# Two of eight gate multiplies a slot moved from VectorE to GpSimd, and an earlier residual

## The chip, the cores and the metric

One core of a Trainium2 chip runs the whole program. The metric is the device time of one launch in microseconds, as the median of several runs; the profile is one further execution.

## What is computed

The input x has 8 sequences of 1024 tokens with 128 features, in float32. Three layers follow each other, each added to x: half of a feed-forward block, an attention-like mixing, and half of the same feed-forward block again, each on layer-normalised rows.

```python
x = x + 0.5 * ffn(layernorm(x))
x = x + attn(layernorm(x))
x = x + 0.5 * ffn(layernorm(x))

def ffn(h):                       # peer: product-key experts, plus a small MLP
    q   = (h @ w_queries.T)       # 2 sides, 4 heads
    sim = q . keys                # 128 keys a side and head
    sx, ix = top_k(sim[0], 8); sy, iy = top_k(sim[1], 8)
    scores, pos = top_k(sx[:, None] + sy[None, :], 8)
    indices = (ix * 128 + iy)[pos]                # of 2048 experts
    ew  = silu(h . down_embed[indices]) * softmax(scores)
    return silu(h @ w_gate.T) * (h @ w_up.T) @ w_down.T + sum(ew * up_embed[indices])

def attn(h):
    q, k, v = split(rms_norm(h) @ w_qkv.T)        # q, k are rms-normalised too
    w = exp(k); y = sigmoid(q) * cumsum(w * v) / (cumsum(w) + 1e-6)
    u, g = split(y @ w_swiglu.T)
    return (u * silu(g)) @ w_out.T
```

## The kernel before

**Slots.** The 8192 tokens are 16 blocks of 4 tiles of 128 tokens. A block goes through the feed-forward layer twice, and each pass of a block is a slot: 32 slots, n = 0 to 31, in an order that starts with ten first passes and then alternates second and first ones. Five engines each run the same `body(n, ...)` for every slot, in an order of operations written out by hand, and meet through counting semaphores. The mixing layer of a block m is spread over later slots in five stages; `mixed(n, stage)` gives the blocks that have this stage in slot n. Because a block starts in two of three slots, the slots of the middle repeat in threes.

**The experts of a tile.** All 2048 experts are computed densely: `experts_down(n, t)` multiplies tile t with all of down_embed into banks of `stream`, and ScalarE's `take_down` writes silu of it to `sg[:, t % 2]`, 16 x 128 values in a partition. Which experts a token uses, and with what weight, comes as a product of two small one-hot tensors: `gates(n, t)` on TensorE multiplies `hot_b` (VectorE's `one_hot(n, t)`, L1128, 128x4096 in f16) with `vbd` (VectorE's `weigh_hot`, L1111, moved to its place by a DMA of the SP queue) into PSUM's `gate[:, h]`, in two halves h = 0, 1. VectorE's `weigh(n, t, h)` (L1138) then multiplies the half of `sg` with the half of `gate`, in place, 128x1024 values, and counts `sg_d`; eight of them in a slot. `experts_up(n, t)` (L522) waits for both halves and adds up into `acc`. `gates(n, t + 1)` half h waits for `weigh(n, t, h)`, since it overwrites the same half of `gate`.

**The ranking.** In the same slot VectorE finds the keys of the next slot: `best_x`, `best_y` (MAX8, L975, L980), `where_x`, `where_y` (FIND_INDEX8, L989, L993) tile by tile, then the pair sums in `pairs` (L999, L1002), `rank_pairs` (16 MAX8 and 16 FIND_INDEX8, L1012 to L1019), `pick_first`, `pick_second`, `halve`, `join`, `coordinates`, `to_slots` (L1090), `first_hot`, `weigh_hot` and `one_hot(n + 1, 0)`. `one_hot(n + 1, 1)` opens the next body. The marks of the slots in this text are the ends of `one_hot(n, 1)`.

**PSUM.** `stream` has three banks, given out in one written order (`stream_uses`): TensorE waits in `empty(...)` until the engine that reads a bank's last tenant is done. Tenants are sims, down, mlp (all emptied by ScalarE), "turn" (`take_turned`), "zt" (`take_z`, L703), "yt" (`take_y`, L751), "o" (`mix_out` on TensorE, L466, emptied by VectorE's `mix_residual`, L1160, which adds attention's output to x).

**ScalarE's order in a slot.** `take_residual(n - 1)`, `take_y` (stage 4), `take_sims(n + 1, 2)`, `take_down(n, 1)`, `take_gate` (stage 4), `take_sims(n + 1, 3)` (which waits for `where_y(n + 1, 1)`), `statistics(n + 2)`, `take_down(n, 2)`, `mix_statistics` (stage 0), `normalise(n + 2)`, `take_down(n, 3)`, `take_turned`, `mix_rows` (stage 0), the softmax's exponential between two table loads with `exponentials` (stage 1) between, `take_offset`, `take_z` (stage 0), `take_sims(n + 2, 0)`, `take_down(n + 1, 0)`, `take_mlp` (L614, L616: `act_g` and `act_u`), `take_sims(n + 2, 1)`, `store_twice` (L620), `take_qkv`, `mean_squares` (stage 0).

**GpSimd's order.** `residual(n - 1)` (L922), the MLP's product `act_g * act_u` (L932, 128x1024), `weigh_values` and `prefixes` (stage 2, L893, L903), `divisors` (stage 3, L911 to L916), `deviation`, `qk_scales`, `mix_scales` (L874), `low_part`. Waits on `hot_d`, VectorE's count of one_hots, keep the longer pieces behind `one_hot(n, 1)`, `one_hot(n, 2)` and `one_hot(n, 3)`. `act_u` is free once L932 is done, until the `take_mlp` of the next slot.

The stages of mixing in the three kinds of slot of the middle: slot 15 has stages 1, 2 and 4; slot 16 has 0, 2 and 3; slot 17 has 0, 1, 3 and 4.

Of the kernel before, what the change touches and what calls it, by code (L numbers as in the profile page):

```python
# [27 lines left out]
TPB = 4  # L28
# [3 lines left out]
NA = 16  # L32
# [11 lines left out]
def emit(nc, x, w_qkv_t, w_swiglu_t, w_out_t, w_queries, keys_t, down_t, up, w_gu_t, w_down_t, out):  # L44
# [6 lines left out]
    with ExitStack() as ctx:  # L51
# [125 lines left out]
        sg_d = sem("sg_d")  # L177
        up_mm = sem("up_mm")
# [75 lines left out]
        def totalled(n):  # L254

            return [m // 2 for m in mixed(n, 2) if m % 2]

# [106 lines left out]
        tail = x_t  # L364
        bclamp = bits[:].rearrange("p r c -> p (r c)").bitcast(F32)
# [37 lines left out]
        def _(pe):  # L403
# [96 lines left out]
            def gates(n, t):  # L500

                if t < 2:
                    pe.wait_ge(vbd_in if t else vbd0_in, 64 * (n + 1))
                pe.wait_ge(hot_d, 4 * n + t + 1)
                for h in range(2):
                    wait(pe, sg_d, 8 * n + 2 * t + h - 1)
                    for i in range(16):
                        g = 16 * h + i
                        o = gate[:, h, i // 8, (i % 8) * 64:(i % 8 + 1) * 64]
                        for part in range(2):  # L510
                            mm = pe.matmul(o, hot_b[:, t % 2, g, :],  # L511
                                           vbd[:, t, :, g, part, :],
                                           start=(part == 0), stop=(part == 1))
                    mm.then_inc(g_mm, 1)

            def experts_up(n, t, odd):
# [3 lines left out]
                pe.wait_ge(sg_d, 8 * n + 2 * t + 2)  # L520
# [68 lines left out]
        def _(act):  # L589
# [17 lines left out]
            def take_mlp(m, odd):  # L607
                wait(act, up_mm, 4 * (m - 1))
                wait(act, mlp_d, m)
                for j in range(4):  # L610
                    act.wait_ge(mlp_mm, 4 * m + j + 1)
                    o = bank("mlp", m, j)
                    if j < 2:
                        act.activation(act_g[:, odd, j, :], o, ACT.Silu).then_inc(mlp_out, 1)  # L614
                    else:
                        act.copy(act_u[:, j - 2, :], o).then_inc(mlp_out, 1)  # L616

# [140 lines left out]
            def body(n, cur, nxt, second, odd):  # L758
# [13 lines left out]
                for m in mixed(n, 4):  # L772
                    take_gate(m)
                if second and n > -2:
                    rows_there(n + 2)
# [7 lines left out]
                for m in mixed(n, 0):  # L783
                    mix_statistics(m)
                if second and n > -2:
                    normalise(n + 2)
# [45 lines left out]
        def _(pool):  # L832
# [85 lines left out]

            def residual(n):
# [4 lines left out]
            def body(n, cur, nxt, second, odd):  # L924
# [14 lines left out]
                if cur:  # L939
                    pool.wait_ge(hot_d, 4 * n + 3)  # L940
                if second and n > -2:
                    deviation(n + 2)
                for m in mixed(n, 3):
                    if m % 2:
                        divisors(m)
                for m in mixed(n, 1):
                    qk_scales(m)
                if cur:
                    pool.wait_ge(hot_d, 4 * n + 4)
                for m in mixed(n, 0):  # L950
                    mix_scales(m)
# [10 lines left out]
        def _(dve):  # L962
# [169 lines left out]
            def weigh(n, t, h):  # L1132
# [3 lines left out]
                s = sg[:, t % 2].rearrange("p a (q g) -> p a q g", q=Q)[:, :, :, h * GR // 2:(h + 1) * GR // 2]  # L1136
                g = gate[:, h].rearrange("p c f -> p (c f)").rearrange("p (g q a) -> p a q g", q=Q, a=NA)
                dve.tensor_tensor(s, s, g, ALU.mult).then_inc(sg_d, 1)  # L1138
# [23 lines left out]
            def body(n, cur, nxt, second, odd):  # L1162
# [39 lines left out]
                if cur:  # L1202
# [3 lines left out]
                    weigh(n, 1, 1)  # L1206
# [25 lines left out]
                if cur:  # L1232
                    weigh(n, 2, 1)
                elif nxt:
# [5 lines left out]
                if nxt:  # L1240
                    rank_pairs(n + 1)
                    pick_first(n + 1)
                if cur:
                    weigh(n, 3, 0)
                for m in mixed(n, 4):
                    mix_residual(m)
# [82 lines left out]
```

## Time and profile before

| | |
|---|---|
| median of 3 runs | 1619.04 us (1618.84 to 1619.55) |
| the profiled execution | 1620.48 us, of which span 1618.7 us |
| TensorE (PE) busy | 1502.7 us, 93% |
| VectorE (DVE) busy | 1556.8 us, 96%, 5996 instructions |
| ScalarE (ACT) busy | 1088.4 us, 67% |
| GpSimd (POOL) busy | 417.2 us, 26%, 359 instructions |
| L1138, the gate multiplies | 256, 304.8 us, 1206 ns each |
| L1128, the one_hots | 128, 301.2 us, 2373 ns each |
| granted TensorE clock, mean | 0.989 |

Busy time is the time in which at least one instruction of an engine is under way; consecutive instructions of an engine overlap a little, so the length of one is more than the time by which it pushes the next back. A busy share of 96% is a mean over all slots, and the first 58.7 us are preparation, when no slot is complete.

### The profile page before, as it was taken

How to read it: one execution, taken by the hardware profiler on the slowest of the kernel's cores; microseconds unless marked ns; L12 is line 12 of the kernel's file. 1: busy time of each engine (PE TensorE's matmuls, PEld its weight loads, DVE VectorE, ACT ScalarE, POOL GpSimd, SP SyncE). 2: the span in 40 equal slices, each digit the busy share in tenths (PEclk: the TensorE clock that was granted, in tenths of full speed). 3: DMA queues.
4: the chain of work that ended last, by engine and by line, in shares of the span. 5: the costliest groups of instructions: out<-in, count | busy, mean ns of one | idle time of the engine just before them, and what ended most of it. 6: DMA issues, size and time to landing. Idle time of an engine off the chain costs nothing. (4 is left out here: it accounts for less than half of the span.)

```text
span 1618.7 us, 53235 instructions
## 1 busy us (share of the span) xinstructions
PE 1502.7 (93%) x20960; PEld 1325.7 (82%) x20960; DVE 1556.8 (96%) x5996; ACT 1088.4 (67%) x2964; POOL 417.2 (26%) x359
## 2 busy tenths in 40 slices
PE   2999999999999999999999999999999998989997
PEld 1788888988888888888788888788887887878887
DVE  5999999999999999999999999999999999999994
ACT  5567867766876678676758766686777755555641
POOL 3011223323222421243213324212422142211001
PEclk8999999999999999999999999999999999999999
DMA  5111101111101111011110111101111001111011
GB/s 182 28 28 28 28 4 27 29 28 28 28 2 28 28 35 28 2 35 28 34 28 4 33 28 34 28 5 32 28 34 34 22 15 34 34 35 34 12 29 37
DMA packets 26154, 48.51 MB, mean 30 GB/s; under 512 B 4528, under 2 KB 5680, under 8 KB 25776
## 3 DMA queue, kind: packets, MB, share of 16 engines
q1 hardware_dynamic: 25904, 45.11, 10.7%
q8 instruction: 165, 2.70, 0.7%
q14 instruction: 85, 0.70, 0.2%
HBM read 7.34 MB, written 4.19 MB: 7 GB/s over the span
## 5 line engine op out<-in xcount | busy, mean ns | idle before, releaser
L522 PE MATMUL acc<-upw,sg 128*128 128x128 f32 x4096 | 484.6, 277 | 0.0
L522 PEld LDWEIGHTS acc<-upw,sg 128*128 128x128 f32 x4096 | 470.0, 192 | 2.6
L604 ACT ACTIVATE sg<-stream 128x512 f32<-128x512 f32 x512 | 305.9, 598 | 171.5 <-PE stream L489 147.0
L487 PE MATMUL stream<-xs,down 128*128 128x128 f16 x2048 | 353.6, 220 | 36.7 <-ACT flipped L751 15.5
L488 PE MATMUL stream<-xs,down 128*128 128x128 f16 x2048 | 353.2, 220 | 0.0
L489 PE MATMUL stream<-xs,down 128*128 128x128 f16 x2048 | 353.1, 220 | 0.0
L1138 DVE TENSOR_TENSOR sg<-sg,gate 128x1024 f32<-128x1024 f32 x256 | 304.8, 1206 | 26.1 <-PE gate L511 26.1
L511 PEld LDWEIGHTS gate<-vbd,hot_b 128*128 128x128 f16 x8192 | 258.8, 99 | 63.0 <-DMA vbd<-vw 43.9
L511 PE MATMUL gate<-vbd,hot_b 128*128 128x64 f16 x8192 | 270.0, 194 | 37.0 <-DMA vbd<-vw 27.1
L1128 DVE TENSOR_TENSOR hot_b<-iota_b,b 128x4096 f16<-128x4096 f16 x128 | 301.2, 2373 | 0.0
L487 PEld LDWEIGHTS stream<-xs,down 128*128 128x128 f16 x2048 | 201.7, 98 | 56.8 <-ACT flipped L751 22.3
L922 POOL TENSOR_TENSOR x_all<-x_all,x_t 128x512 f32<-128x512 f32 x32 | 40.7, 1272 | 779.8 <-DVE hot_b L1128 750.7
L488 PEld LDWEIGHTS stream<-xs,down 128*128 128x128 f16 x2048 | 201.7, 98 | 4.2 <-issue 0.3
L489 PEld LDWEIGHTS stream<-xs,down 128*128 128x128 f16 x2048 | 201.6, 98 | 0.0
L596 ACT COPY cand_x<-stream 128x64 f32<-128x64 f32 x128 | 27.5, 215 | 238.3 <-DVE idx_y L993 209.3
L598 ACT COPY sim<-stream 128x512 f32<-128x512 f32 x256 | 139.0, 599 | 1.6 <-PE stream L477 1.5
L993 DVE FIND_INDEX8 idx_y<-top_y,sim 128x8 uint16<-128x128 f32 x512 | 136.8, 282 | 0.0
L975 DVE MAX8 cand_x<-sim 128x8 f32<-128x128 f32 x512 | 110.4, 275 | 4.8 <-issue 4.8
L475 PE MATMUL stream<-keyw,xs 128*128 128x512 f16 x256 | 98.7, 385 | 16.2 <-DVE x_all L1160 9.3
L980 DVE MAX8 top_y<-sim 128x8 f32<-128x128 f32 x512 | 109.5, 274 | 0.0
L476 PE MATMUL stream<-keyw,xs 128*128 128x512 f16 x256 | 98.5, 385 | 0.0
L477 PE MATMUL stream<-keyw,xs 128*128 128x512 f16 x256 | 98.4, 384 | 0.0
(141 smaller groups left out, 2626.6 us busy)
## 6 DMA issues: line engine op xcount, KB each, us to landing
vbd<-vw SPq DMA_DIRECT2D x128, 192.0 KB, 3.6
vbd<-vw SPq DMA_DIRECT2D x128, 64.0 KB, 2.0
out<-x_all SPq DMA_DIRECT2D x16, 256.0 KB, 2.1
x_all<-x SPq DMA_DIRECT2D x1, 3584.0 KB, 12.6
sg<-down_t SPq DMA_DIRECT2D x1, 1024.0 KB, 6.7
x_all<-x SPq DMA_DIRECT2D x1, 512.0 KB, 3.5
sg<-w_gu_t SPq DMA_DIRECT2D x1, 256.0 KB, 4.3
w_qkv<-w_qkv_t SPq DMA_DIRECT2D x1, 192.0 KB, 3.8
```

Of the source, the lines that this page charges most:

```text
L487: pe.matmul(o, down[:, 0, e], xs[:, odd, 0, tok], start=True, stop=False)
L488: pe.matmul(o, down[:, 0, e], xs[:, odd, 1, tok], start=False, stop=False)
L489: mm = pe.matmul(o, down[:, 1, e], xs[:, odd, 0, tok], start=False, stop=True)
L511: mm = pe.matmul(o, hot_b[:, t % 2, g, :], vbd[:, t, :, g, part, :], start=(part == 0), stop=(part == 1))
L522: pe.matmul(acc[:, t, :], sg[:, t % 2, a, :], upw[:, a, :], start=(a == 0), stop=False)
L598: act.copy(sim[:, t % 2, j * 512:(j + 1) * 512], keys).then_inc(sim_out, 1)
L604: act.activation(sg[:, t % 2, 4 * j:4 * j + 4, :].rearrange("p a t -> p (a t)"), bank(f"down {t}", m, j), ACT.Silu).then_inc(dn_out, 1)
L975: dve.max(cand_x[:, t * H + h, NA:], keys_x(t)[h]).then_inc(top_d, 1)
L980: dve.max(top_y[:, t * H + h, :], keys_y(t)[h]).then_inc(top_d, 1)
L993: dve.max_index(idx_y[:, t * H + h, :], top_y[:, t * H + h, :], keys_y(t)[h]).then_inc(top_d, 1)
L1128: dve.tensor_tensor(by_pair(hot_b[:, t % 2]), by_pair(iota_b[:, None, :].broadcast_to([P, GR, P])), b_2[:, odd, t * GR:(t + 1) * GR, None, ...
L1138: dve.tensor_tensor(s, s, g, ALU.mult).then_inc(sg_d, 1)
```

## The change

In each slot, the second halves of tiles 1 and 2 (`LENT`) are no longer weighed by VectorE. ScalarE copies that half of the gates from PSUM to SBUF, in the order in which `sg` needs it, into `act_u`, which is idle by then (`lend_gate`), and GpSimd multiplies the half of `sg` with the copy (`weigh_lent`). TensorE's next `gates` waits for the copy in place of the weigh, and `experts_up` waits for GpSimd's multiply as well. `take_mlp` waits for it too, since it overwrites `act_u`. On ScalarE the copies stand ahead of `rows_there` and ahead of `normalise`; on GpSimd the multiplies stand behind the waits for `one_hot(n, 2)` and `one_hot(n, 3)`, and `deviation`, `mix_scales`, `qk_scales` and the odd `divisors` are in another order behind them. On VectorE `mix_residual` stands right behind `rank_pairs`, ahead of `pick_first` and `weigh(n, 3, 0)`, where it stood behind both.

```diff
+        LENT = (1, 2)
+        KEPT = [(t, h) for t in range(TPB) for h in range(2) if not (h and t in LENT)]
...
+        def weighed(n, t, h):
+            return len(KEPT) * n + KEPT.index((t, h)) + 1
...
+        def lent(n, t):
+            return len(LENT) * n + LENT.index(t) + 1
...
+        def permuted(h):
+            return gate[:, h].rearrange("p c f -> p (c f)").rearrange("p (g q a) -> p a q g", q=Q, a=NA)
...
+        lent_gate = act_u[:].rearrange("p c t -> p (c t)").rearrange("p (a q g) -> p a q g", a=NA, q=Q)
...
     tensor: gates(n, t)
-                    wait(pe, sg_d, 8 * n + 2 * t + h - 1)
+                    owner, u = (n, t - 1) if t else (n - 1, TPB - 1)
+                    if owner >= 0 and (u, h) in KEPT:
+                        pe.wait_ge(sg_d, weighed(owner, u, h))
+                    elif owner >= 0:
+                        pe.wait_ge(gate_out, lent(owner, u))
...
     tensor: experts_up(n, t)
-                pe.wait_ge(sg_d, 8 * n + 2 * t + 2)
+                pe.wait_ge(sg_d, weighed(n, t, 0 if t in LENT else 1))
+                if t in LENT:
+                    pe.wait_ge(half_d, lent(n, t))
...
     scalar: take_mlp(m)
+                wait(act, half_d, len(LENT) * m)
...
+            def lend_gate(n, t):
+                act.wait_ge(g_mm, 8 * n + 2 * t + 2)
+                act.wait_ge(mlp_d, n + 1)
+                wait(act, half_d, lent(n, t) - 1)
+                act.copy(lent_gate, permuted(1)).then_inc(gate_out, 1)
...
     scalar: body
                 for m in mixed(n, 4):
                     take_gate(m)
+                if cur:
+                    lend_gate(n, 1)
                 if second and n > -2:
                     rows_there(n + 2)
...
                 for m in mixed(n, 0):
                     mix_statistics(m)
+                if cur:
+                    lend_gate(n, 2)
                 if second and n > -2:
                     normalise(n + 2)
...
+            def weigh_lent(n, t):
+                pool.wait_ge(gate_out, lent(n, t))
+                pool.wait_ge(dn_out, 16 * n + 4 * t + 4)
+                pool.tensor_tensor(half_of(t, 1), half_of(t, 1), lent_gate, ALU.mult).then_inc(half_d, 1)
...
     gpsimd: body
                 if cur:
                     pool.wait_ge(hot_d, 4 * n + 3)
+                    weigh_lent(n, 1)
                 if second and n > -2:
                     deviation(n + 2)
+                if cur:
+                    pool.wait_ge(hot_d, 4 * n + 4)
+                    weigh_lent(n, 2)
+                for m in mixed(n, 0):
+                    mix_scales(m)
+                for m in mixed(n, 1):
+                    qk_scales(m)
                 for m in mixed(n, 3):
                     if m % 2:
                         divisors(m)
-                for m in mixed(n, 1):
-                    qk_scales(m)
-                if cur:
-                    pool.wait_ge(hot_d, 4 * n + 4)
-                for m in mixed(n, 0):
-                    mix_scales(m)
...
     vector: body
                     weigh(n, 1, 0)
                     if nxt:
                         best_there(n + 1, 2)
-                    weigh(n, 1, 1)
...
-                if cur:
-                    weigh(n, 2, 1)
-                elif nxt:
+                if nxt and not cur:
                     wait_apart(dve, tail_d, at(n + 1, "pairs_b"))
...
                 if nxt:
                     rank_pairs(n + 1)
-                    pick_first(n + 1)
-                if cur:
-                    weigh(n, 3, 0)
                 for m in mixed(n, 4):
                     mix_residual(m)
+                if nxt:
+                    pick_first(n + 1)
+                if cur:
+                    weigh(n, 3, 0)
```

## Rows read from the trace of the kernel before

**Rows 1.** Stretches: length; busy PE, PEld, DVE, ACT, POOL; slots 15, 16, 17 last

```profile
58.70:495.30 436.60, 417.49 (x5863) 372.95 (x5861) 426.16 (x1676) 320.41 (x903) 109.46 (x94) 0.99 0.10 24
495.30:1294.80 799.50, 762.86 (x10625) 672.76 (x10624) 788.47 (x3003) 574.61 (x1609) 232.79 (x200) 1.00 0.10 26
1294.80:1582.20 287.40, 266.09 (x3839) 235.00 (x3835) 286.80 (x1100) 154.07 (x354) 56.82 (x41) 1.00 0.12 30
796.40:844.50 48.10, 46.75 (x697) 41.28 (x697) 47.24 (x188) 30.35 (x74) 10.99 (x10) 1.00 0.12 29
844.50:894.50 50.00, 46.36 (x621) 41.19 (x618) 49.93 (x188) 37.56 (x113) 20.07 (x16) 1.00 0.10 22
894.50:946.50 52.00, 49.81 (x678) 43.60 (x677) 51.15 (x191) 40.90 (x122) 13.29 (x12) 1.00 0.11 28
```

**Rows 2.** The waits, longest first: us in total, times, longest

```profile
ACT cand_x L596 <- DVE idx_y L993: 209.3, 32, 10.0
PE gate L511 <- DMA vbd<-vw: 27.1, 20, 3.1
PE stream L487 <- ACT flipped L751: 15.5, 12, 2.2
PE stream L487 <- DVE x_all L1160: 13.0, 10, 1.4
PE stream L475 <- DVE x_all L1160: 9.3, 6, 1.6
```

**Rows 3.** Groups of instructions by line: busy us, mean ns of one

```profile
L1138 DVE TENSOR_TENSOR sg<-sg,gate 128x1024 f32<-128x1024 f32 x256 | 304.8, 1206 | 26.1 <-PE gate L511 26.1
L932 POOL TENSOR_TENSOR act_g<-act_g,act_u 128x1024 f32<-128x1024 f32 x32 | 75.6, 2363 | 19.2 <-DVE hot_b L1128 19.2
L903 POOL TENSOR_TENSOR wkv<-wkv 128x256 f32<-128x256 f32 x56 | 58.2, 1039 | 4.4
L616 ACT COPY act_u<-stream 128x512 f32<-128x512 f32 x64 | 37.6, 587 | 3.6
L620 ACT COPY a<-ab_t 128x256 f16<-128x256 f16 x32 | 13.1, 410 | 46.9 <-DVE ab_t L1090 46.9
```

**Rows 4.** VectorE in order of time, slot 17: start us, length us, instruction

```profile
913.32 1.20 DVE L1138 TENSOR_TENSOR sg<-sg,gate 128x1024 f32<-128x1024 f32 x1
914.44 0.41 DVE L999 TENSOR_TENSOR pair<-cand_x,top_y 128x256 f32<-128x256 f32 x1
```

**Rows 5.** ScalarE in order of time, slot 17, around `take_down(n, 3)` and `mix_rows`

```profile
914.52 0.60 ACT L604 ACTIVATE sg<-stream 128x512 f32<-128x512 f32 x1 [1.53 <-PE stream L489]
917.91 1.28 ACT L692 ACTIVATE scaled<-x_all,shift,r 128x128 f32<-128x128 f32 x3
```

**Rows 6.** TensorE in order of time, slots 16 and 17

```profile
847.28 0.31 PE L511 MATMUL gate<-vbd,hot_b 128*128 128x64 f16 x5 [1.01 <-DVE sg L1138]
927.77 0.23 PE L487 MATMUL stream<-xs,down 128*128 128x128 f16 x1 [0.24 <-ACT flipped L703]
```

**Rows 7.** GpSimd and VectorE, slots 10 and 16; `hot_b` min/median/max ns

```profile
555.94 1.27 POOL L915 TENSOR_TENSOR wkv<-wkv,q_exp 128x512 f32<-128x512 f32 x1
556.58 2.79 DVE L1128 TENSOR_TENSOR hot_b<-iota_b,b 128x4096 f16<-128x4096 f16 x1
L1128 DVE TENSOR_TENSOR hot_b<-iota_b,b x128: 2260/2282/3773, 54.2 to 1590.3; 128x4096 f16<-128x4096 f16 x128
863.10 0.42 DVE L999 TENSOR_TENSOR pair<-cand_x,top_y 128x256 f32<-128x256 f32 x1
863.32 0.53 POOL L877 TENSOR_TENSOR gain_x<-r,ones 128x4 f32<-128x4 f32 x1
```

**Rows 8.** ScalarE in slots 16 and 17, GpSimd in slot 17

```profile
859.79 1.63 ACT L669 ACTIVATE xn<-x_all,shift,rstd 128x128 f32<-128x128 f32 x4
911.36 1.63 ACT L669 ACTIVATE xn<-x_all,shift,rstd 128x128 f32<-128x128 f32 x4
911.92 1.64 POOL L874 TENSOR_TENSOR r<-ve,mhalf 128x8 f32<-128x8 f32 x1 [3.08 <-DVE hot_b L1128]
```

More of the change, by code:

```diff
@@ L177, in emit @@
         sg_d = sem("sg_d")
+        gate_out = sem("gate_out")
+        half_d = sem("half_d")
         up_mm = sem("up_mm")
@@ L256, in totalled, with half_of @@
             return [m // 2 for m in mixed(n, 2) if m % 2]
+        LENT = (1, 2)
[6 more added lines that the diff above has]
+            return gate[:, h].rearrange("p c f -> p (c f)").rearrange("p (g q a) -> p a q g", q=Q, a=NA)
+        def half_of(t, h):
+            return sg[:, t % 2].rearrange("p a (q g) -> p a q g", q=Q)[:, :, :, h * GR // 2:(h + 1) * GR // 2]
         def schedule(body):
@@ L1135, in weigh @@
                 dve.wait_ge(g_mm, 8 * n + 2 * t + h + 1)
-                s = sg[:, t % 2].rearrange("p a (q g) -> p a q g", q=Q)[:, :, :, h * GR // 2:(h + 1) * GR // 2]
-                g = gate[:, h].rearrange("p c f -> p (c f)").rearrange("p (g q a) -> p a q g", q=Q, a=NA)
-                dve.tensor_tensor(s, s, g, ALU.mult).then_inc(sg_d, 1)
+                dve.tensor_tensor(half_of(t, h), half_of(t, h), permuted(h), ALU.mult).then_inc(sg_d, 1)
             def invert(m):
@@ L1241, in body @@
                     rank_pairs(n + 1)
+                for m in mixed(n, 4):
+                    mix_residual(m)
+                if nxt:
                     pick_first(n + 1)
@@ L1244, in body @@
                     weigh(n, 3, 0)
-                for m in mixed(n, 4):
-                    mix_residual(m)
                 if nxt:
```

## The prediction

> **What bounds the kernel now.** I read the page's table of busy times first, then the same sums stretch by stretch, then the waits of TensorE, and only then single instructions in order of time. The slots of the middle repeat in threes, so one window of each kind stands for them [rows 1]: I call them A (slot 15, also 9, 12, 18, 21, 24), B (slot 16, also 10, 13, 19, 22) and C (slot 17, also 11, 14, 20, 23). Together a triple takes 150.1 us. Subtract the busy columns from the length and two engines are nearly full: VectorE is idle 0.9, 0.1 and 0.9 us in A, B and C, TensorE 1.4, 3.6 and 2.2 us. So VectorE sets the pace, and TensorE stands right behind it: whatever VectorE gives up, at most 7.2 us in a triple can be won before TensorE is the bound. The waits of TensorE say what these microseconds are [rows 2]: the vbd transfer (behind VectorE's `weigh_hot`), the bank that `mix_residual` empties (13.0 / 10 = 1.3 us each time in A, 9.3 / 6 = 1.55 in C), the bank that ScalarE's `take_y` empties. ScalarE has 11 to 18 us idle in a slot and GpSimd 30 or more, but a mean says nothing of the place where the new work goes.
>
> **What VectorE gives up.** Two multiplies of 128x1024 leave it in each slot, `weigh(n, 1, 1)` and `weigh(n, 2, 1)`. One lasts 1.206 us [rows 3], but the next instruction starts before it ends: one from 913.32 is followed by the pair sums at 914.44 [rows 4], 1.12 us later. I take 1.125, 2.25 us a slot, 6.75 in a triple, 72 us over 32 slots: far more than is won, if TensorE and ScalarE don't follow.
>
> **What ScalarE takes on.** Two copies of 128x1024 from PSUM, read in another order. The nearest row is `take_mlp`'s copy, 0.587 us for 512 elements, so 1.17 us for 1024; the other end is the 0.410 us of `a_2`'s 256 elements with a repeated operand, four times that, 1.64 us [rows 3]. VectorE reads the same view of `gate` at 1.2 ns an element, so the order by itself needn't cost, and I take the low end, 1.1 once the overlap with its neighbour is off. The first copy stands where ScalarE waits 209.3 / 32 = 6.5 us for `where_y` anyway [rows 2]; TensorE ends gates(n, 1) somewhat ahead of that, so of the copy between 0 and 1.1 us stick out, and I take 0.4. The second stands behind `mix_statistics` (kinds B and C) and costs its whole 1.1. Both lie ahead of `take_down(n, 3)`, ahead of which ScalarE idles 1.53 us for TensorE in C [rows 5]. 0.4 + 1.1 = 1.5: it just fits. With copies of 1.64 it is 0.9 + 1.6 = 2.5, and ScalarE is 1 us late.
>
> **Why C gives nothing.** From that wait on ScalarE works without a gap through `take_down(n, 3)`, `take_turned`, `mix_rows`, a table load, `exponentials`, a second table load and `take_z`, and TensorE's `experts_down(n + 1, 0)` starts at 927.77, released by `take_z` [rows 5, 6]. The chain's head is TensorE's own down(3), so its 13 us hold nothing of VectorE. Moving `mix_residual` ahead of `pick_first` and a weigh frees its bank by their length earlier, and the 1.55 us wait [rows 2] goes; but TensorE then meets the zt bank at the same 927.7. The stall only changes its name. What is left of C is 0.1 us.
>
> **Why A and B give most of it.** In A there is no `take_z`; the `mix_residual` wait of 1.3 us goes and TensorE gets 1.3 us ahead. VectorE gains 2.25 there and needs it: it enters B late, and TensorE waits 1.01 us for its first weigh [rows 6]. From B to C the path is VectorE's `to_slots`, ScalarE's store_twice, take_qkv, mean_squares and take_y, then down(1): TensorE's other 2.2 us of idle time in B. VectorE's end of it comes earlier by what VectorE gains over A and B, 4.5 us, within TensorE's 1.35 + 3.64 = 5.0 us of idle time there. `mix_residual` may now wait for `mix_out`: ranking ends 2.25 us sooner, about when TensorE's four matmuls end, so 0 to 0.2 us, hidden in VectorE's slack in A and C. None of the moved steps issues a DMA.
>
> **What GpSimd's multiply costs VectorE.** Its price: `act_g` times `act_u` has the same 1024 elements, all contiguous, in 2.363 us [rows 3]. Here one operand is 64 runs of 16 elements. The other end is four of the adds on 256 elements in two runs, 4 x 1.039 = 4.2 us. I take 2.4, as length and operand types match. TensorE shouldn't wait for it: between gates(n, t) and `experts_up(n, t)` it has a whole up, down and gates of the neighbouring tiles to do; without that cover copy and multiply would cost 3.5 us each time. But VectorE can: `one_hot` started 0.64 us into a GpSimd multiply and lasted 2.79 us where its median is 2.28, and in the other direction a GpSimd add of only 4 elements lasted 0.53 us while VectorE made the pair sums [rows 7]. Two instructions that both read SBUF twice take turns. The first lent multiply starts right behind one_hot(n, 2); eight MAX8, a weigh and eight index searches outlast it before one_hot(n, 3), so it is hidden, nearly so in B, where four prefix adds stand ahead of it. The second starts when the copy is there, and that stands behind `mix_statistics` in B and C alone; in A nothing is late. In B: copy from 859.8 + 0.4 to 861.3, less the 1.0 us by which B starts earlier, 860.3, multiply to 862.7; pair sums at 863.10 - 1.13 - 1.0 = 861.0 [rows 7, 8]: 1.7 us late. In C: copy to 911.36 + 0.4 + 1.1 = 912.9, multiply to 915.3; pair sums at 914.44 - 1.13 = 913.3 [rows 4, 8]: 2.0 us late, which eats what VectorE gained in C and costs no time, as C isn't VectorE's. `mix_scales` now comes behind that multiply, 915.3 + 1.64 and two short ones, 917.4, and `mix_rows` started at 917.91 [rows 5, 8]: 0.5 us to spare. No row shows the pair sums held up by a long GpSimd instruction; if they are not, the bound below, B loses nothing.
>
> The Trainium skill (SBUF — State Buffer, "Who interferes with whom") says that a VectorE instruction with two SBUF inputs contends with a GpSimd instruction that reads SBUF and that the later one fully blocks. By that rule the 1.7 us stand as above; without it a triple gains 1.7 us more. The rule speaks against this change, and the two rows agree with it.
>
> **The sum.** A and B together: 4.5 - 1.7 = 2.8, C 0.1: 2.9 us in a triple. Slots 9 to 24 are six A, five B, five C: 5 x 2.9 and 1.3 for the odd A, 16 us. Slots 0 to 8 have 19.1 us of TensorE idle time in nine slots, 2.1 each against 2.3 in the middle [rows 1]; three are of kind C; I take 0.9 each, 8 us. In slots 25 to 30 no block starts its mixing, ScalarE has 133 us idle, VectorE 0.6, and TensorE 21.3, mostly on vbd, which VectorE drives: there the whole 2.25 us is won, 13 us for six slots with 0.5 off for where TensorE comes first. Slot 31 and the start give nothing. 16 + 8 + 13 = 37 us. The profiled execution, 1620.48 us (its span 1618.7 and 1.8 around it), becomes 1583.5; against the median of 1619.04, 1.4 lower, it is 1582.
>
> **Rivals.** (1) As above, 1572 to 1592: 0.5. (2) Hidden everywhere: no blocking, and C wins its stalls. Then each slot gains the smaller of 2.25 and TensorE's idle time: 1.35 + 2.25 + 2.2 = 5.8 in a triple, 30 in the middle, 14 at the start, 13.5 at the end, 1561. Against it stands ScalarE's gapless chain in C. 0.13 for 1560 to 1572. (3) ScalarE is late: copies of 1.64 us bring it 1 us late at down(3) in C, and about as much in B, which TensorE then waits for down the chain: 2.9 - 2 = 0.9 us a triple, 5 + 3 + 12 = 20 us, 1599. For it: 1.5 of 1.53 us are used up. 0.18 for 1592 to 1612. (4) GpSimd's multiply is slow on short runs. Each extra us delays the pair sums by 1 in A, B and C, 3 us a triple, and from 0.5 us extra also `mix_scales`, hence `mix_rows` in C's chain. The 2.9 us of a triple are gone at 2.4 + 1.0 = 3.4 us; with the 13 us of the end still won, it decides at about 3.6 us. At 4.2 a triple loses 3 x 1.8 - 2.9 = 2.5, slots 0 to 24 lose 20 and the end keeps 9: 1630. For it: no row has runs of 16; against it: length and operand types are those of L932. 0.14 for slower. (5) Gains and new waits cancel, within 3.2 us: 0.05.
>
> **Chances.** 0.2% is 3.2 us, about what these runs (1618.84 to 1619.55) can tell from nothing. Faster: 0.50 + 0.13 + 0.18 = 0.81; same 0.05; slower 0.14. The range from 1564 to 1608 leaves out part of (2), a little of (3), and (4), 0.2 in all. The likeliest case by itself is 1572 to 1592.
>
> **What would show it.** After: VectorE 192 weighs of 1.2 us; GpSimd 64 multiplies of 2.4 us, or over 3.5 if (4) holds; ScalarE 64 copies near 1.1 us. TensorE's waits on x_all gone, those on `take_z`'s bank grown to about 1.5 to 2 us in C; C still near 52 us, A and B near 46.8 and 48.6 us. The pair sums idle or stretched in B and C by some 1.5 us. I am wrong if C shortens by over a microsecond (its chain isn't what I read), if ScalarE shows no wait ahead of down(3) in C and the zt wait passes 2.5 us, or if the slots of the end gain less than 2 us each.

## The result: 1605.1 us, 14 us less, where 37 were forecast

The changed kernel takes 1605.1 us (median of 4 runs, 1604.03 to 1605.9) beside 1619.3 us for the kernel before on the same chip (4 runs, 1618.84 to 1623.81): a ratio of 0.9903, 95% interval 0.9886 to 0.992. The profiled execution took 1605.9 us, its span is 1603.8. The direction was forecast and the time lies inside the stated range, but the gain is 14 us, not 37: it lies outside the range of the favoured case (1572 to 1592) and inside that of rival 3, whose mechanism isn't the one at work.

The table of busy times comes first, as before. Line numbers have moved: `weigh` is L1182, `one_hot` L1174, the lent multiply L961, the lent copy L650, the first pair sums L1045.

```profile
PE 1505.8 (94%) x20960; PEld 1335.3 (83%) x20960; DVE 1519.2 (95%) x5932; ACT 1146.2 (71%) x3028; POOL 572.4 (36%) x423
```

VectorE lost 64 multiplies, yet is still busy for 95% of the span. The same stretches as in [rows 1] follow: slots 0 to 8, 9 to 24, 25 to 30, and then slots 15 (kind A), 16 (B), 17 (C), and 18 (A). Columns: length; busy PE, PEld, DVE, ACT, POOL; granted clock of TensorE as a share of the full one; DMA share; GB/s.

```profile
59.70:490.60 430.90, 415.67 (x5856) 371.84 (x5853) 417.41 (x1659) 335.35 (x920) 152.57 (x112) 0.99 0.10 24
490.60:1288.20 797.60, 766.96 (x10635) 681.55 (x10633) 770.89 (x2972) 604.22 (x1642) 310.09 (x232) 0.99 0.11 26
1288.20:1567.70 279.50, 266.36 (x3833) 236.62 (x3829) 277.87 (x1088) 165.29 (x366) 85.33 (x53) 0.99 0.12 30
789.00:837.60 48.60, 48.60 (x728) 43.26 (x726) 44.88 (x187) 34.24 (x79) 15.92 (x12) 1.00 0.11 29
837.60:887.70 50.10, 46.44 (x606) 41.37 (x603) 50.03 (x187) 38.02 (x113) 24.77 (x18) 0.97 0.10 23
887.70:940.20 52.50, 50.17 (x696) 44.59 (x693) 50.17 (x189) 43.45 (x125) 18.19 (x14) 1.00 0.11 27
940.20:987.20 47.00, 47.00 (x700) 41.67 (x698) 44.91 (x186) 32.67 (x77) 15.92 (x12) 1.00 0.10 25
```

Slots 0 to 8 gained 5.7 us (forecast 8), slots 9 to 24 only 1.9 (forecast 16), slots 25 to 30 7.9 (forecast 13); the start became 1.0 us longer and slot 31 with the end 0.4 shorter. So 14 of the missing 23 us are missing in the middle. There:

- **B is as long as it was**, 50.1 us, and VectorE is busy for 50.03 of it, against 49.93 before [rows 1]. Two multiplies left and as much time came in.
- **A is 47.0 us** with TensorE never idle, near the 46.8 forecast. In four of the six A it is 48.5 to 48.8, again with TensorE full (slot 15 above): TensorE enters it with a delay.
- **C is 51.0 us**, and 52.5 in slots 17 and 20.

Added up over slots 9 to 24, the five B are 251.2 us (forecast 243), the six A 288.5 (forecast 281), the five C 258.1 (forecast 259.5): 8 us are missing in B and 8 in A, and C gives 1.4 back.

**What fills B.** VectorE in order of time in slot 16 (start us, length us, instruction), leaving out the index searches and the MAX8, which have their usual length:

```profile
853.64 1.20 DVE L1182 TENSOR_TENSOR sg<-sg,gate 128x1024 f32<-128x1024 f32 x1
854.76 1.97 DVE L1045 TENSOR_TENSOR pair<-cand_x,top_y 128x256 f32<-128x256 f32 x1
...
860.01 0.22 DVE L1060 TENSOR_TENSOR step_x<-idx_x 128x128 f16<-128x128 uint16 x1
860.15 1.36 DVE L1062 TENSOR_TENSOR wexp<-score 128x128 f32<-128x128 f32 x1
```

And GpSimd in the same stretch:

```profile
854.08 2.37 POOL L961 TENSOR_TENSOR sg<-sg,act_u 128x1024 f32<-128x1024 f32 x1 [0.75 <-issue]
856.41 1.81 POOL L912 TENSOR_TENSOR r<-ve,mhalf 128x8 f32<-128x8 f32 x1
858.30 0.20 POOL L915 TENSOR_TENSOR gain_x<-r,ones 128x4 f32<-128x4 f32 x1
858.46 0.20 POOL L916 TENSOR_TENSOR shift<-r,mix_centre 128x8 f32<-128x8 f32 x1
858.62 1.29 POOL L949 TENSOR_TENSOR wkv<-wkv,offset 128x512 f32<-128x512 f32 x1
859.98 1.38 POOL L953 TENSOR_TENSOR wkv<-wkv,q_exp 128x512 f32<-128x512 f32 x1
```

Lay the one over the other. The pair sums start at 854.76, inside GpSimd's multiply, and end at 856.73, 0.28 us after it: 1.97 us where they took 0.42 [rows 7]. I call such a VectorE instruction *held*: it is under way for longer than alone, and ends when GpSimd's has ended. That was foreseen. Then `wexp<-score` starts at 860.15, 0.17 us into the divisors' second instruction, and ends 0.15 us after it: 1.36 us. It took 0.27 us before (this row of the groups by line is of the kernel before: busy us, mean ns):

```profile
L1016 DVE TENSOR_TENSOR wexp<-score 128x128 f32<-128x128 f32 x32 | 8.8, 274 | 0.0
```

That was not foreseen. The change put the odd blocks' `divisors` behind both multiplies, so three GpSimd instructions of 1.3 us came to lie beside another part of VectorE's chain. 1.55 + 1.09 = 2.6 us of holding eat the 2.25 us of the two multiplies; in return `one_hot(n, 3)` is held less (2.44 us in this slot, 2.79 in slot 10 of before, [rows 7]). In A, where the forecast had nothing late, the pair sums take 0.68 us for 0.41.

**What delays TensorE.** Its waits (us in total, times, longest), the lines that answer to [rows 2], and last VectorE's wait for TensorE, which was 26.1 us [rows 3]:

```profile
PE stream L507 <- ACT flipped L737: 20.6, 9, 3.2
PE gate L535 <- DMA vbd<-vw: 18.8, 14, 2.9
PE stream L507 <- ACT flipped L785: 14.4, 8, 2.4
DVE sg L1182 <- PE gate L535: 40.0, 18, 7.4
```

Both waits on `x_all` are gone, and the bank that `take_z` empties (L737) has taken their place, as forecast; the bank of `take_y` (L785) stays at 2.4 us. Now TensorE in order of time behind the `take_z` wait of slot 14 and the `take_y` wait of slot 16. Then stretches of 3.4 us in the windows view: from the end of that `take_y` wait, the one after it, and from the end of that `take_z` wait:

```profile
771.28 0.23 PE L507 MATMUL stream<-xs,down 128*128 128x128 f16 x1 [2.33 <-ACT flipped L737]
884.40 0.29 PE L507 MATMUL stream<-xs,down 128*128 128x128 f16 x1 [2.38 <-ACT flipped L785]
```

```profile
884.30:887.70 3.40, 3.30 (x33) 3.30 (x34) 3.40 (x3) 2.25 (x6) 0.00 (x0) 0.52 0.71 155
887.70:891.10 3.40, 3.40 (x49) 2.35 (x47) 1.57 (x9) 1.87 (x4) 3.30 (x2) 1.00 0.59 177
771.50:774.90 3.40, 3.40 (x36) 3.40 (x34) 3.40 (x4) 2.02 (x4) 0.00 (x0) 0.50 0.00 0
```

For 3.4 us the granted clock is 0.50 of the full one, the 1.2 of the two levels 1.2 and 2.4 GHz. TensorE is behind by half of that afterwards, 1.7 us. The kernel before has one such stretch in slots 9 to 24, the changed kernel six (from 621.3, 771.5, 884.2, 1034.4, 1071.9 and 1222.1), and each of the six begins within 0.4 us of the end of one of these 2.3 to 2.4 us waits. Slots 9 to 24 have ten such waits, so four of them are not followed by one. Five more stretches at 1.7 are 8.5 us: the 48.6 us in A and the 52.5 us in C. The lengths bear the price out. C and the A behind it take 98.0 us together where no stretch falls on them (slots 8 and 9), 99.5 to 99.8 with one (four pairs) and 101.1 with two (slots 20 and 21). The column of the clock shows 0.97 in slot 16, 0.99 over the whole: easy to overlook.

**What went as priced.** Groups by line (busy us, mean ns of one):

```profile
L1182 DVE TENSOR_TENSOR sg<-sg,gate 128x1024 f32<-128x1024 f32 x192 | 232.0, 1216 | 40.0 <-PE gate L535 40.0
L961 POOL TENSOR_TENSOR sg<-sg,act_u 128x1024 f32<-128x1024 f32 x64 | 154.0, 2407 | 179.8 <-ACT act_u L650 94.8 <-DVE hot_b L1174 74.5 <-issue 10.5
L650 ACT COPY act_u<-gate 128x1024 f32<-128x1024 f32 x64 | 64.5, 1008 | 212.3 <-PE gate L535 212.3
L1045 DVE TENSOR_TENSOR pair<-cand_x,top_y 128x256 f32<-128x256 f32 x32 | 42.8, 1339 | 0.0
L1062 DVE TENSOR_TENSOR wexp<-score 128x128 f32<-128x128 f32 x32 | 14.7, 458 | 0.0
```

The multiply takes 2.407 us (forecast 2.4), the copy 1.008 (1.1), the weigh 1.216. In C `take_down(n, 3)` still waits 0.60 us for TensorE: the copies fit.

### The profile page after: what moved, and what is told of

The parts are those of the page before. It is cut to its first block and busy times, and to the rows that moved or that the text cites. A ratio compares the mean times of both kernels' runs of the same rounds, so it can differ in the third digit from the quotient of the medians.

```text
span 1603.8 us, 53439 instructions
## 1 busy us (share of the span) xinstructions
PE 1505.8 (94%) x20960; PEld 1335.3 (83%) x20960; DVE 1519.2 (95%) x5932; ACT 1146.2 (71%) x3028; POOL 572.4 (36%) x423
## 5 line engine op out<-in xcount | busy, mean ns | idle before, releaser
L507 PE MATMUL stream<-xs,down 128*128 128x128 f16 x2048 | 362.2, 223 | 35.2 <-ACT flipped L737 20.6
L630 ACT ACTIVATE sg<-stream 128x512 f32<-128x512 f32 x512 | 302.6, 597 | 96.1 <-PE stream L509 72.5
L508 PE MATMUL stream<-xs,down 128*128 128x128 f16 x2048 | 361.9, 223 | 0.0
L509 PE MATMUL stream<-xs,down 128*128 128x128 f16 x2048 | 361.7, 223 | 0.0
L1174 DVE TENSOR_TENSOR hot_b<-iota_b,b 128x4096 f16<-128x4096 f16 x128 | 297.6, 2348 | 0.0
L535 PE MATMUL gate<-vbd,hot_b 128*128 128x64 f16 x8192 | 265.7, 194 | 27.9 <-DMA vbd<-vw 18.8
L1182 DVE TENSOR_TENSOR sg<-sg,gate 128x1024 f32<-128x1024 f32 x192 | 232.0, 1216 | 40.0 <-PE gate L535 40.0
L507 PEld LDWEIGHTS stream<-xs,down 128*128 128x128 f16 x2048 | 205.0, 100 | 49.7 <-ACT flipped L737 26.1
L961 POOL TENSOR_TENSOR sg<-sg,act_u 128x1024 f32<-128x1024 f32 x64 | 154.0, 2407 | 179.8 <-ACT act_u L650 94.8
L650 ACT COPY act_u<-gate 128x1024 f32<-128x1024 f32 x64 | 64.5, 1008 | 212.3 <-PE gate L535 212.3
L508 PEld LDWEIGHTS stream<-xs,down 128*128 128x128 f16 x2048 | 204.7, 100 | 6.0 <-issue 0.3
L509 PEld LDWEIGHTS stream<-xs,down 128*128 128x128 f16 x2048 | 205.0, 100 | 0.0
L1021 DVE MAX8 cand_x<-sim 128x8 f32<-128x128 f32 x512 | 111.7, 286 | 4.8 <-issue 4.8
L495 PE MATMUL stream<-keyw,xs 128*128 128x512 f16 x256 | 99.1, 387 | 8.2 <-POOL xs L888 5.0
L496 PE MATMUL stream<-keyw,xs 128*128 128x512 f16 x256 | 98.9, 386 | 0.0
```

The lines of the kernel that those rows point to most:

```text
L507: pe.matmul(o, down[:, 0, e], xs[:, odd, 0, tok], start=True, stop=False)
L508: pe.matmul(o, down[:, 0, e], xs[:, odd, 1, tok], start=False, stop=False)
L509: mm = pe.matmul(o, down[:, 1, e], xs[:, odd, 0, tok], start=False, stop=True)
L535: mm = pe.matmul(o, hot_b[:, t % 2, g, :], vbd[:, t, :, g, part, :], start=(part == 0), stop=(part == 1))
L630: act.activation(sg[:, t % 2, 4 * j:4 * j + 4, :].rearrange("p a t -> p (a t)"), bank(f"down {t}", m, j), ACT.Silu).then_inc(dn_out, 1)
L961: pool.tensor_tensor(half_of(t, 1), half_of(t, 1), lent_gate, ALU.mult).then_inc(half_d, 1)
```

## The experiments

**1. Nothing in place of the two multiplies.** The kernel before, in which the half tiles (1, 1) and (2, 1) aren't weighed at all, and TensorE waits for neither of the two; residual and GpSimd's order stay. Its output isn't the kernel's any more.

```
-                    weigh(n, 1, 1)
...
-                if cur:
-                    weigh(n, 2, 1)
-                elif nxt:
+                if nxt and not cur:
```

> The kernel before without weigh(n, 1, 1) and weigh(n, 2, 1), and with nothing in their place: these two half tiles stay unweighed, no copy, no GpSimd multiply, the residual and GpSimd's order as before. Theory (VectorE's gain is real, GpSimd's multiplies take it back by holding up VectorE's two-input instructions in slots of kind B, and TensorE's clock falls behind the waits that are left): A about 47, B about 48, C about 51 us, near 1588 to 1595 us. Rival (VectorE was never worth more than this, TensorE and ScalarE hold the rest): the same as the changed kernel, 1602 to 1607. Second rival (my forecast's own sum): 1575 to 1582.

1582.26 us, ratio 0.9761 [0.9745, 0.9777], less than the 1588 to 1595 expected. B is 47.6 us, C 49.7 to 51.0, A 48.3 to 48.6. This is all that taking the multiplies off VectorE can bring while the rest stands: 38 us. 17 of them are in the middle of the profiled execution (its slots 9 to 24 take 782.4 us against 799.5 in [rows 1]); at 1586.8 us that one is the longest of the four, with four stretches at half clock there. In A TensorE and no longer VectorE is the bound: its row of slot 15 has the same busy time as length. In B (slot 16, the first row) VectorE still is.

```profile
830.50:878.10 47.60, 46.33 (x623) 41.14 (x620) 47.53 (x187) 37.50 (x113) 19.62 (x16) 1.00 0.10 24
781.90:830.50 48.60, 48.60 (x727) 43.27 (x725) 44.70 (x187) 32.45 (x77) 10.97 (x10) 1.00 0.13 33
```

**2. With ScalarE's copies, without GpSimd's multiplies.** The same, and ScalarE makes both copies, which nothing reads; the two half tiles stay unweighed.

```
+            def lend_gate(n, t):
+                act.wait_ge(g_mm, 8 * n + 2 * t + 2)
+                act.wait_ge(mlp_d, n + 1)
+                act.copy(lent_gate, permuted(1)).then_inc(gate_out, 1)
```

> As the run before, but ScalarE makes its two copies a slot and TensorE waits for them; GpSimd still multiplies nothing. Theory: the copies fit in ScalarE's waits, so within 4 us of the kernel without them. Rival (the copies push the chain to take_z and take_y back): 8 us or more slower than without them, with longer waits of TensorE on the zt and yt banks.

1582.12 us, 0.976 [0.9743, 0.9776]: as experiment 1 to 0.1 us. ScalarE's copies cost nothing. Rival 3 (ScalarE late) falls. The price of a stretch at half clock shows here too: C with the A behind it takes 97.9 us in the two pairs without one and 99.5 to 99.7 in the four with one.

**3. The residual alone.** The kernel before, with `mix_residual` right behind `rank_pairs`.

```
                 if nxt:
                     rank_pairs(n + 1)
+                for m in mixed(n, 4):
+                    mix_residual(m)
```

> The kernel before with mix_residual right behind rank_pairs and nothing else changed. Theory: TensorE's waits on x_all (22 us in all) go, in C a wait on take_z's bank of like length comes instead, and VectorE, which sets the pace, gains nothing: 1615 to 1620 us. Rival (the earlier residual is what made the changed kernel faster): 1605 to 1610.

1619.63 us, 0.9991 [0.9982, 1.0001]: no difference. The stall on `x_all` went, and TensorE met `take_z`'s bank instead (18.4 us in 9 waits where it had 7.9), as the prediction said of C; but A gained nothing: it is 47.9 us in three slots and 48.9 in three, where it was 48.1 in five and 49.0 in one.

**4. The change without the move of the residual.**

```
-                for m in mixed(n, 4):
-                    mix_residual(m)
                 if nxt:
...
+                for m in mixed(n, 4):
+                    mix_residual(m)
```

> The changed kernel with mix_residual back behind pick_first and weigh(n, 3, 0). Theory: A has TensorE as its bound once the multiplies are off VectorE, so the 1.3 us wait on x_all costs there: 1607 to 1613. Rival (the residual does nothing): 1604 to 1606. Rival of the other run (the residual made all the gain): near 1619.

1608.04 us, 0.9929 [0.9913, 0.9946]. The changed kernel has 0.9903 [0.9886, 0.992]: the move is worth some 3 us where VectorE has given work away, hardly clear of the spread, and nothing where it hasn't. Beside experiment 2 this kernel has GpSimd's two multiplies and its new order, and is 25.9 us longer: that is the price of these multiplies. Two places where it falls are seen in the profiled executions: the five B of the middle take 250.9 us beside 239.9, and slots 9 to 24 have six stretches at half clock beside three. TensorE never waits for a multiply of GpSimd's: L961 is in no wait of the changed kernel's trace.

**5 to 7. Sending GpSimd's instructions elsewhere.** If holding is the cause, it should be enough to bring GpSimd's reads beside something that isn't held. 5: in the changed kernel the odd `divisors` wait until `wexp` has been computed. 6: the second lent multiply waits until the pair sums are done. 7: in B slots `weigh(n, 2, 1)` stays on VectorE and the divisors run ahead of the wait for `hot_b`.

```
# 5
                 for m in mixed(n, 3):
                     if m % 2:
+                        pool.wait_ge(tail_d, at(n + 1, "shifted"))
                         divisors(m)
# 6
                     pool.wait_ge(hot_d, 4 * n + 4)
+                    if nxt:
+                        pool.wait_ge(tail_d, at(n + 1, "pairs_b"))
                     weigh_lent(n, 2)
# 7
+        def lent_in(n):
+            return (1,) if any(m % 2 for m in mixed(n, 3)) else (1, 2)
...
```

> The changed kernel, but GpSimd's odd divisors (three instructions of 1.3 us, kind B alone) wait until VectorE has made wexp. Theory (a VectorE instruction with two SBUF inputs waits for a GpSimd instruction under way): wexp in B back from 1.36 to 0.28 us, B 1 us shorter unless the divisors, now 1.8 us later, hold up pick_first's two-input instructions by as much: 1599 to 1604 us. Rival (the long wexp is off the path): 1604 to 1606.

> The changed kernel, but GpSimd's second lent multiply of a slot waits until VectorE's pair sums are done, so it runs beside MAX8 and FIND_INDEX8 alone. Theory: the pair sums fall from 2.25 to 0.7 us in B and from 2.6 to 0.7 in C; B becomes 1.5 us shorter, also since the divisors move behind wexp, but mix_scales and mix_rows come up to 1 us later and take part of it back: 1594 to 1602 us. Rival (the pair sums' wait isn't on the path): 1604 to 1607, B still 50.1.

> The changed kernel, but in the slots with odd divisors (kind B) weigh(n, 2, 1) is VectorE's again and GpSimd has only the first lent multiply, with the divisors ahead of the wait for one_hot(n, 3), as before. Theory: in B the second multiply saved 1.1 us and cost 1.6 + 1.1, so B comes to about 49 us and the whole to 1597 to 1602. Rival (VectorE's count of weighs is what matters, each is 1.125 us): B longer by 1.1, 1608 to 1611.

Measured: (5) 1605.12 us, 0.9901 [0.9881, 0.992]; (6) 1611.04, 0.9929 [0.9912, 0.9947]; (7) 1607.63, 0.9917 [0.9897, 0.9937]. None gains on the changed kernel, where 1599 to 1604, 1594 to 1602 and 1597 to 1602 were expected. In (5) `wexp` is short again, but the next VectorE instructions aren't: `bits<-pos`, a comparison of 16-bit positions with a constant, and `pick<-pos,first_pair` take 1.18 and 1.66 us instead of 0.23 and 0.68, beside the divisors and `low_part`. In (6), slot 16, the pair sums take 0.41 us, and then, VectorE first:

```profile
860.65 0.41 DVE L1047 TENSOR_TENSOR pair<-cand_x,top_y 128x256 f32<-128x256 f32 x1
...
864.48 0.28 DVE L1064 TENSOR_TENSOR wexp<-score 128x128 f32<-128x128 f32 x1
...
867.31 1.29 DVE L1076 COPY pos<-pos 128x256 uint16<-128x256 uint16 x1
868.63 1.18 DVE L1078 TENSOR_SCALAR bits<-pos 128x256 uint16<-128x256 uint16 x1
```

```profile
861.46 2.37 POOL L961 TENSOR_TENSOR sg<-sg,act_u 128x1024 f32<-128x1024 f32 x1 [2.25 <-DVE pair L1050]
...
867.17 1.28 POOL L953 TENSOR_TENSOR wkv<-wkv,q_exp 128x512 f32<-128x512 f32 x1
868.40 1.32 POOL L954 TENSOR_TENSOR wkv<-wkv,offset 128x512 f32<-128x512 f32 x1
```

The whole multiply of 2.37 us lies beside index searches and MAX8 and costs VectorE nothing. But what is queued behind it on GpSimd moves along and holds others: the copy of positions (0.29 us in experiment 5) takes 1.29, `bits<-pos` 1.18. In (7) the two pair sums are held by the divisors, 1.40 and 1.43 us. B is 50.9, 50.4 and 50.7 us: each time the holding changed its place. In slot 16 of (5) 1.93 us came for the 1.09 of `wexp`, and in (6) 2.9 us (with 0.98 on `pick<-pos,first_pair`) for the 2.6 of pair sums and `wexp`. In (7) 2.05 us came for these 2.6, and a multiply of 1.1 us back on VectorE.

**8. GpSimd busy, but not reading.** To see whether it is GpSimd's reading that holds VectorE, or only its being later on the chain: the second lent multiply is replaced by a memset of `act_u` (that half tile stays unweighed).

```
+                if t == 1:
                     pool.tensor_tensor(half_of(t, 1), half_of(t, 1), lent_gate, ALU.mult).then_inc(half_d, 1)
+                else:
+                    pool.memset(act_u[:].rearrange("p c t -> p (c t)").bitcast(U16), 0).then_inc(half_d, 1)
```

> The changed kernel, but GpSimd's second multiply of a slot is a memset of act_u (2048 elements of 16 bits, about 1.8 us) at the same place, which reads nothing; that half tile stays unweighed. Theory (VectorE is held only by GpSimd instructions that read SBUF): the pair sums last 0.7 us though a GpSimd instruction is under way, B about 48.8 us, 1594 to 1600. Rival (any GpSimd instruction holds it): pair sums above 1.5 us, the time about that of the changed kernel less 2 to 3 us for the shorter instruction.

1585.98 us, 0.9784 [0.9759, 0.981], 19 us less than the changed kernel and less than the 1594 to 1600 expected. In slot 16, VectorE and then GpSimd:

```profile
850.37 0.42 DVE L1048 TENSOR_TENSOR pair<-cand_x,top_y 128x256 f32<-128x256 f32 x1
```

```profile
849.66 1.80 POOL L964 MEMSET act_u<- 128x2048 uint16 x1 [0.73 <-issue]
```

The memset starts at the multiply's place and is under way when the pair sums start, 0.71 us into it and 1.09 us before its end, and they take their 0.42 us. So it isn't GpSimd's being busy that holds them but what the multiply does in SBUF and the memset doesn't. B is 48.8 us, the length forecast for it (48.6), and slots 9 to 24 show no stretch at half clock. The 19 us aren't the price of the pair sums alone. The memset is 0.6 us shorter than the multiply, and what is queued behind it falls beside other instructions of VectorE: `wexp` is free at 0.27 us, while `step_x<-idx_x` takes 0.77 for 0.22 and the copy of positions 1.08 for 0.29.

**9 and 10. ScalarE's queue.** `take_y`'s wait is left in TensorE's path. ScalarE comes to it behind `mean_squares`, at the end of the slot ahead, of a block that is only in stage 0; here that goes behind `take_gate` of the next slot, in the changed kernel (9) and in the kernel before (10).

```
                 for m in mixed(n, 4):
                     take_gate(m)
                 if cur:
                     lend_gate(n, 1)
+                for m in mixed(n - 1, 0):
+                    mean_squares(m)
...
-                for m in mixed(n, 0):
-                    mean_squares(m)
```

> The changed kernel with ScalarE's mean_squares moved from the end of its slot to behind take_gate of the next, where ScalarE waits for gates. Theory: TensorE's 2.4 us wait on the yt bank at the end of B goes, and with it the half-speed stretches that follow it; B itself stays near 50 us where VectorE sets it, so the gain is only in clock and in slots where TensorE is behind: 1600 to 1604. Rival (that wait is on the path): 1590 to 1596. Rival (the clock falls for no reason of the waits): as many half-speed stretches as in the changed kernel, 1604 to 1607.

> The kernel before with mean_squares moved to behind take_gate of the next slot, nothing lent. Theory: TensorE's wait on the yt bank (15.5 us in all) goes, but VectorE sets the pace and C's start is its: 1614 to 1619 us. Rival (that wait is worth the same 12 us in either kernel): 1606 to 1610.

(9) 1593.05 us, 0.9828 [0.981, 0.9845]: 12 us less than the changed kernel, which is the rival's range and not the expected one. (10) 1619.24, 0.9986 [0.9976, 0.9995]: next to nothing, as expected. TensorE's waits in (9):

```profile
PE stream L507 <- ACT flipped L737: 20.3, 9, 3.2
PE gate L535 <- DMA vbd<-vw: 20.3, 17, 2.9
```

The 14.4 us on L785 have left the list, slots 9 to 24 hold one stretch at half clock instead of six, four of the six A are 46.9 to 47.1 us and two 48.6, and C is 50.1. The five waits of 2.3 us on L737 in these slots have stayed; one of them is followed by half clock, where four were. B stays at 50.1, with VectorE busy 50.03 of it:

```profile
831.30:881.40 50.10, 48.84 (x674) 42.92 (x671) 50.03 (x186) 38.72 (x110) 24.74 (x18) 1.00 0.10 23
881.40:931.40 50.00, 46.28 (x630) 41.45 (x626) 49.97 (x188) 39.97 (x111) 22.01 (x14) 1.00 0.11 28
```

One reordering on ScalarE is worth 12 us in the changed kernel and 2 in the one before: which engine's waits count depends on who sets the pace.

**11 and 12. An earlier second copy.** On top of (9): the second copy ahead of `mix_statistics`, in B slots alone (11) or in every slot (12), so that the multiply begins earlier and ends nearer to the start of the pair sums; the divisors' third instruction waits for `wexp`.

```
+                if cur and mixed(n, 2):
+                    lend_gate(n, 2)
                 for m in mixed(n, 0):
                     mix_statistics(m)
-                if cur:
+                if cur and not mixed(n, 2):
                     lend_gate(n, 2)
...
+                if n is not None:
+                    pool.wait_ge(tail_d, at(n + 1, "shifted"))
```

> The changed kernel with the squares moved, and GpSimd's work of kind B put beside VectorE's MAX8 and FIND_INDEX8: the second copy ahead of mix_statistics (slots with stage 2 alone), so the multiply ends before the pair sums; the odd divisors' third instruction waits for wexp. Theory (VectorE waits for a GpSimd instruction under way, and only where the two meet): the pair sums of B back to 0.7 us, wexp's wait at most 0.5, B 48 to 48.7 us, the whole 1583 to 1588. Rival (B's length has another cause than these waits): 1591 to 1595.

> As the run before, with the second copy ahead of mix_statistics in every slot, so in kind C too. Theory: C's pair sums are free of the multiply as well, but ScalarE waits about 1 us for gates(n, 2) at the head of the chain that ends in take_z, and TensorE's wait on the zt bank grows from 2.3 to about 3: no gain or 3 us lost against the run before, 1584 to 1592. Rival (VectorE sets C too by now): 4 us or more won.

(11) **1583.4 us**, 0.9772 [0.9756, 0.9788]: it beats the kernel before by 2.3% and the changed one by 22 us, with the whole computation in it. (12) 1587.66, 0.9797 [0.9781, 0.9814]. Slots 15, 16 and 17 of (11), and its pair sums and `wexp`:

```profile
777.30:824.30 47.00, 47.00 (x699) 41.66 (x697) 44.92 (x187) 35.20 (x94) 15.92 (x12) 1.00 0.12 30
824.30:873.60 49.30, 47.98 (x638) 41.94 (x635) 49.23 (x187) 37.66 (x103) 24.70 (x18) 1.00 0.10 23
873.60:923.70 50.10, 47.39 (x638) 42.55 (x635) 50.07 (x189) 39.63 (x117) 22.02 (x14) 0.97 0.11 29
```

```profile
841.45 1.17 DVE L1049 TENSOR_TENSOR pair<-cand_x,top_y 128x256 f32<-128x256 f32 x1
...
846.05 1.36 DVE L1066 TENSOR_TENSOR wexp<-score 128x128 f32<-128x128 f32 x1
```

B lost the 0.8 us by which the pair sums got shorter and no more: `wexp` is still held, by the divisors' second instruction, to which I had given no wait. In (12) C falls from 50.1 to 48.8 or 50.2 us, but A grows from 47.0 to 48.5 and takes it back, and the whole is 4 us longer than (11). In A, slot 18 here, TensorE is busy from end to end, and at full clock:

```profile
927.00:975.40 48.40, 48.40 (x724) 43.06 (x722) 44.83 (x186) 36.53 (x96) 15.92 (x12) 1.00 0.10 23
```

C and A together take 97.0 us in (11) and 97.3 in (12) where no stretch at half clock falls on them: TensorE bounds the two together, and what VectorE wins in C it can't keep. Why the whole is 4 us longer, these runs don't settle. An A of 48.5 us by itself is therefore no sign of half clock.

## Why the prediction was wrong in size

**Right, and confirmed by a run of its own.** VectorE sets the pace and TensorE stands right behind (experiment 1: without the two multiplies A has no idle time of TensorE left). The prices: multiply 2.407 us against 2.4, copy 1.008 against 1.1. The copies are hidden (2). `mix_residual` moved doesn't shorten C, its stall changes name to `take_z`'s bank (3). A multiply of GpSimd that reads SBUF holds the pair sums: 1.55 us in slot 16 where 1.7 was said, 1.94 in slot 17 (2.35 against 0.41) where 2.0 was said. TensorE's wait on L737 is 2.33 us each time in the middle, somewhat over the 1.5 to 2 forecast. By the Trainium skill (SBUF — State Buffer, "Who interferes with whom") a VectorE instruction with two SBUF inputs contends with GpSimd's reads and not with GpSimd's mere writes; the pair sums beside multiply (1.97 us) and beside memset (0.42 us) agree.

**The step that failed: "A and B together: 4.5 − 1.7 = 2.8".** B gained nothing. Its VectorE time was worked out as 2 x 1.125 off and 1.7 on. The trace has 2.25 off, 1.55 on for the pair sums, another 1.09 on for `wexp`, and 0.35 off at `one_hot(n, 3)`: 0.04 more than before, and busy 50.03 us beside 49.93. The missing term is `wexp`: I counted whom the *new* GpSimd instruction holds and not whom the three *old* ones hold that the change moves behind it. Experiments 5, 6 and 7 show the same from the other side: each removes a hold and gets others. The same term is missing at the end: in slots 25 and 27 the second pair sum takes 1.42 us for 0.35, held by the divisors.

**The second term missing: TensorE's clock.** The sum let TensorE's idle time go to 0 in A and took the remaining waits at their own length. In the trace six waits of 2.3 to 2.4 us are each followed by 3.4 us at half clock, some 1.6 us on top, where there was one before: some 8 us in the middle, of which four stretches make up most of A's missing 8 and two lengthen C, and one more in the slots of the end (slot 28, 47.1 us, gained nothing). What was seen as a wait that "only changes its name" isn't the same wait if the engine behind it has become the bound.

**The third: the limit was nearer than read.** "At most 7.2 us in a triple can be won" took TensorE's idle time as recoverable. With the multiplies simply gone, a triple is 147.1 us where a stretch at half clock falls into it, 3.0 less than before (experiment 1), and 145.6 us, 4.5 less, in the one triple without; rival 2 had 5.8. 38 us for the whole kernel is the ceiling of this change, and my 37 assumed a VectorE that is held for 1.7 us in each B. Against that ceiling stand the 25.9 us that GpSimd's multiplies and their order cost (experiment 4 beside 2), and 3 us of the residual's move come back.

**The rivals.** (2) "hidden everywhere", 1561: false, VectorE is held and the limit is 1582. (3) ScalarE late, 1592 to 1612, the range that the time fell into: false in its mechanism, since the copies cost nothing, so that the time lies there is luck; but (9) shows that ScalarE's place in TensorE's path was worth 12 us, at `mean_squares` and `take_y` and not at the copies. (4) slow on short runs: false, 2.407 us. (5) false as a whole, 14 us and not within 3.2, though in B it is just what happened.

**What the forecast named as signs.** C shortened by 0.9 us, not over 1; ScalarE's wait ahead of down(3) is there, 0.60 us; four of the six slots of the end gained less than 2 us (0.8, 2.1, 1.7, −0.2, 1.5, 2.0): that sign, given as one that would mean I was wrong, is the one that showed.

**Left open.** Each of the six stretches at half clock begins at the end of one of those waits, and what a stretch costs is shown. What decides whether a wait is followed by one isn't. The waits on L785 are gone in (9) and at most 1.1 us in (8), and the two stretches behind them are gone as well; but the five waits on L737 stay at 2.3 us in both, and none or one of them is followed by a stretch where four were. In experiment 4 a stretch (from 921.6) follows two waits of only 1.0 and 1.1 us. So how much of the 12 us of (9) is the wait itself and how much a stretch that happened to stay away can't be said for other kernels.

## What to carry to other kernels

Work handed to GpSimd is priced by what VectorE does beside it, and beside all that is queued behind it on GpSimd: draw both engines' queues over each other for the whole slot, and move everything that reads SBUF on GpSimd beside MAX8 and index searches. When the pace-setting engine gives up time, look next at the longest remaining waits of the one behind it, since they now cost their length and, on TensorE, can cost some of its clock too; here a reordering worth 2 us before the change was worth 12 after it.

## What the runs showed of the hardware beside that

- VectorE instructions on 16-bit data with a single input are held beside GpSimd's SBUF-to-SBUF instructions as well: a copy of 128x256 takes 1.29 us instead of 0.29 and a comparison with a constant 1.18 instead of 0.23 in (6). MAX8, index searches, and the multiplies that take one operand from PSUM aren't: in the changed kernel the longest of 512 MAX8 (L1021) takes 0.34 us with a median of 0.28, and the longest of the 192 multiplies 1.26 with a median of 1.22.
- GpSimd is held in its turn, seen once: a lent multiply that starts 0.60 us into a one_hot of 2.28 us (at 1575.19, slot 31) takes 3.91 us for 2.37.
- GpSimd reads and writes 64 runs of 16 elements as fast as 1024 contiguous ones: 2.407 us against 2.363 [rows 3].
- ScalarE copies 1024 elements from PSUM in permuted order in 1.008 us, less than twice the 0.587 us of 512 [rows 3].
